# Last three tiles of a fused Mamba and feed-forward kernel: a closing section of its own, with separate buffers and banks, VectorE and GpSimd each taking 512 columns

## The chip, the cores and the metric

The kernel runs on 1 core of a Trainium2 chip. The metric is device time in microseconds (us) of one execution, as the median of several. Before the change it is 1989.81 us, the median of 3 runs (1987.98 to 1992.59).

## The reference

`x` is (8, 1024, 256) in f32. A Mamba block with a residual and a layer norm is followed by a feed-forward block with a residual and a layer norm:

```python
proj = x @ in_proj_w.T; hs, gate = proj[..., :512], proj[..., 512:]
u = silu(conv4(hs) + conv_b)
dt, Bm, Cm = rmsnorm of the three parts of u @ x_proj_w.T
dt = softplus(dt @ dt_proj_w.T + dt_proj_b)
h = exp(dt * A) * h + dt * u * Bm            # over 1024 time steps, state 16 per channel
y = (sum over the state of h * Cm + u * D) * silu(gate)
x1 = layernorm(x + y @ out_proj_w.T)
hidden = x1 @ W1 + b1                        # 1024 columns
imag = w_imag * sin(theta + 0.1 * hidden)
q = hidden + (cos(theta) * w_real + sin(theta) * w_imag) * imag * 0.1
out = layernorm(x1 + relu(q) @ W2 + b2)      # W2 is 1024 x 256
```

## The kernel before

The time axis is cut into 64 tiles (0 to 63) of 16 steps; a tile holds 16 steps of 8 sequences, 128 rows in all. Each engine's program is a Python body called for j = -9 to 69, always 16 slots t long, and written out without a hardware loop. Body j does a piece of work for tile j+k where such a tile exists (`j.on(k)`). Engines meet only through counting semaphores, and each runs its own list strictly in order.

The scan of tile j stands in body j: at each step VectorE multiplies the state by its decay (`ah<-X,dA`, L811) and adds the input (`X<-X,bs,ah`, L816), TensorE having spread the input into bank X (`spread_x`, L358). TensorE sums the state into bank Y (`c_products`, L367) four times a tile. What follows a tile's scan is done in later bodies, beside the scans of later tiles:

- VectorE multiplies by the gate (`v`, L833). TensorE transposes v into bank G2 (L420), ScalarE copies it (`vg`, L678), TensorE multiplies by the output weights (`out_proj`, L389), VectorE adds x (`r1`, L883) and takes the statistics (L852, L912). ScalarE takes the roots for both layer norms at once (`rstds`, L583 and L585), VectorE forms the shift (L902), GpSimd writes x1 (L1018). This is a round, once a body.
- Feed-forward. TensorE transposes x1 (L460), ScalarE copies it (L634), TensorE multiplies by W1 in pieces (`up`, L375) into one bank, G1; VectorE copies the first 512 hidden columns out (L906), then ScalarE the other 512 (L706), into one of two buffers `hid`. GpSimd rounds to whole turns and subtracts (`kr`, L994, L1010, L963), ScalarE takes the sine of 1024 columns (L606) into `kf`, GpSimd scales it in 8 pieces (L980) and adds the hidden columns (L986), ScalarE takes the relu (L693), TensorE multiplies by W2 in 8 blocks (`ffn_down`, L383), again into G1. VectorE adds x1 (`r2`, L838) and takes statistics; after a further round GpSimd writes the result (`ot`, L973), and the SP queue stores it in four transfers (L315).

There is one `kr`, one `kf` and one bank G1. A sine needs another function table than exp and ln, so ScalarE loads one before the sine (ACT_TABLE_LOAD at L606) and one after it (L544). In bodies 64 to 69 no scan is left; what the six bodies do is only the feed-forward of tiles 60 to 63 and the norms, in the order that the steady state has.

## Time and profile before

| | us |
|---|---|
| median of 3 runs (lowest, highest) | 1989.81 (1987.98, 1992.59) |
| the profiled execution, its own time | 1994.87 |
| its span, first to last instruction | 1993.1 |
| busy: PE, DVE, ACT, POOL | 1912.0, 1818.4, 1808.3, 1765.5 |
| mean granted clock of TensorE over the span | 0.977 of full speed |
| TensorE idle from 1940 on, at the three waits for a relu | 2.49, 4.21 and 9.68 |

PE is TensorE, DVE VectorE, ACT ScalarE, POOL GpSimd, SP the queue that issues transfers. A row of the timeline gives the start from the beginning of the span, the busy time of the merged group, engine and line, operation, what is written and read, how many, and in brackets how long the engine was idle before and who ended that. L is a line of the kernel. Matmuls in f32 are issued as two instructions each.

### The profile page before, as it was taken

To read this page: it belongs to the slowest core of one execution; us is meant where nothing else is said; L and a number is where in the kernel's file an instruction comes from. 1 tells how busy PE (TensorE), PEld (TensorE's weight loads), DVE (VectorE), ACT (ScalarE), POOL (GpSimd) and SP (SyncE) were. 2 spreads that over 40 slices of the span, in tenths; PEclk is the share of its full clock that TensorE was granted. 3 is DMA by queue.
4 is the path that set the end of the run, shared out by engine and by line. 5 is a ranking of instruction groups with operands and counts; after the bars stand their busy time and mean duration, and the time that the engine had idled before them with its cause. 6 is when DMAs were issued, how large, how long until landed. Compare 5 with 4: busy or idle time off the path is not lost.

```text
span 1993.1 us, 40109 instructions
## 1 busy us (share of the span) xinstructions
PE 1912.0 (96%) x11398; PEld 1236.4 (62%) x11398; DVE 1818.4 (91%) x4158; ACT 1808.3 (91%) x2754; POOL 1765.5 (89%) x2566
## 2 busy tenths in 40 slices
PE   4789999999999999999999999999999999999994
PEld 4445666666666666666666666666666666666553
DVE  3699999999999999999999999999999999999981
ACT  3788999999999999999999999999999999999973
POOL 5758999999999999999999999999999999998555
PEclk7799999999999999999999999999999999999997
DMA  6433243234234333423433432343243234333300
GB/s 140 82 67 64 49 80 73 62 67 79 63 60 80 68 61 73 73 64 64 80 67 60 75 73 64 64 80 67 57 77 73 64 65 79 64 56 72 73 8 11
DMA packets 92571, 134.48 MB, mean 67 GB/s; under 512 B 12669, under 2 KB 88189, under 8 KB 89022
## 3 DMA queue, kind: packets, MB, share of 16 engines
q1 hardware_dynamic: 92350, 131.92, 34.5%
q8 instruction: 92, 1.51, 0.4%
q14 instruction: 129, 1.06, 0.2%
HBM read 71.57 MB, written 58.72 MB: 65 GB/s over the span
## 4 chain that ended last, share of the span: by engine, by line
PE 87%; DVE 5%; issue 3%; ACT 2%; POOL 1%; DVEq 0%; ACTq 0%; POOLq 0%
PE G L375 16%; PE Y L367 12%; PE G L383 11%; PE X L358 11%; PE E L351 10%; PE G L389 5%; PE G L466 3%; PE G L491 3%; PE G L403 3%; PE Y L414 3%; PE Y L496 3%; PE G L475 2%; DVE X L816 2%; DVE ah L811 2%; PE G L408 1%
## 5 line engine op out<-in xcount | busy, mean ns | idle before, releaser
L816 DVE SCALAR_TENSOR_TENSOR X<-X,bs,ah 128x256 f32<-128x256 f32 (+1 forms) x1408 | 815.6, 603 | 27.3 <-PE X L358 7.3
L811 DVE TENSOR_TENSOR ah<-X,dA 128x256 f32<-128x256 f32 (+1 forms) x1408 | 721.9, 534 | 58.9 <-PE Y L367 25.8
L562 ACT ACTIVATE dA<-E 128x1024 f32<-128x1024 f32 x512 | 524.4, 1024 | 78.7 <-PE E L351 77.6
L568 ACT ACTIVATE dA<-dA 128x1024 f32<-128x1024 f32 x512 | 543.1, 1061 | 0.7
L358 PE MATMUL X<-rw,selX 96*128 96x512 bf16 x1024 | 393.0, 384 | 13.6 <-DVE ah L811 12.8
L351 PE MATMUL E<-rw,selE 96*128 96x512 bf16 x1024 | 307.1, 381 | 5.5 <-ACT dA L562 2.9
L375 PEld LDWEIGHTS G<-x1T,wf 128*128 128x128 f32 x2048 | 262.9, 191 | 51.3 <-issue 29.9
L383 PE MATMUL G<-wf,kf 128*128 128x256 f32 x1024 | 275.2, 393 | 16.4 <-ACT kf L693 16.4
L1044 POOL TENSOR_SCALAR cv<-hs,prm 128x128 f32<-128x128 f32 x768 | 277.5, 384 | 0.0
L367 PE MATMUL Y<-ah,cz 128*32 128x512 f32 x2048 | 274.3, 608 | 0.0
L375 PE MATMUL G<-x1T,wf 128*128 128x128 f32 x2048 | 269.8, 275 | 2.3 <-DVE r L838 1.2
L383 PEld LDWEIGHTS G<-wf,kf 128*128 128x128 f32 x1024 | 193.4, 194 | 123.8 <-issue 80.1
L980 POOL TENSOR_SCALAR kf<-kf,amp,turn 128x128 f32<-128x128 f32 x512 | 222.1, 449 | 42.0 <-ACT kf L606 41.9
L358 PEld LDWEIGHTS X<-rw,selX 96*128 96x128 bf16 x1024 | 104.5, 102 | 247.1 <-DVE ah L811 152.5
L351 PEld LDWEIGHTS E<-rw,selE 96*128 96x128 bf16 x1024 | 99.8, 98 | 95.0 <-issue 25.1
L986 POOL TENSOR_TENSOR kf<-kf,hid 128x1024 f32<-128x1024 f32 x64 | 151.8, 2371 | 0.4
L963 POOL TENSOR_TENSOR kr<-hid,kr 128x1024 f32<-128x1024 f32 x64 | 151.6, 2369 | 0.1
L956 POOL TENSOR_TENSOR parts<-rest,parts 128x512 bf16<-128x512 f32 x128 | 148.7, 1162 | 0.3
L375 PEld LDWEIGHTS G<-xT,win 128*128 128x128 f32 x1024 | 138.6, 198 | 16.4 <-issue 3.0
L375 PE MATMUL G<-xT,win 128*128 128x128 f32 x1024 | 139.8, 282 | 3.3 <-issue 2.1
L389 PE MATMUL G<-wo,vg 128*128 128x256 f32 x512 | 131.4, 378 | 0.2 <-ACT vg L678 0.2
L1040 POOL TENSOR_SCALAR cv<-hs,prm 128x128 f32<-128x128 f32 x256 | 112.3, 453 | 14.8 <-ACT hs L717 12.9
(151 smaller groups left out, 3316.0 us busy)
## 6 DMA issues: line engine op xcount, KB each, us to landing
row_store<-parts SPq DMA_DIRECT2D x384, 128.0 KB, 2.4
rw<-row_store SPq DMA_DIRECT2D x192, 256.0 KB, 6.4
xn<-in_x SPq DMA_DIRECT2D x256, 32.0 KB
xk<-in_x SPq DMA_DIRECT2D x256, 32.0 KB
out<-ot SPq DMA_DIRECT2D x256, 32.0 KB
wf<-in_w SPq DMA_DIRECT2D x2, 1024.0 KB, 7.5
rw<-a_parts SPq DMA_DIRECT2D x6, 256.0 KB, 7.4
win<-in_w_in SPq DMA_DIRECT2D x2, 512.0 KB, 4.7
```

Of the source, the lines that this page charges most:

```text
L351: last = T.matmul(E[:, I * i:I * (i + 1)], selE[0:ROWS, :], rw[0:ROWS, j.slot(k, 2), strip(t + i), :], start=True, stop=True)
L358: T.matmul(X[t % 2][:, :], selX[0:ROWS, :], rw[0:ROWS, j.slot(k, 2), strip(t), :], start=True, stop=True).then_inc(s_xb, 1)
L367: last = T.matmul(Y[32 * g:32 * g + 32, :], columns[:, 32 * t:32 * (t + 1)], ah[:, t % ASTEPS, :], start=(h == 0), stop=(h == 3))
L375: last = T.matmul(outp[:, P * (m - m0):P * (m - m0 + 1)], w[:, k, col0 + P * m:col0 + P * (m + 1)], rhs[:, k, :], start=(k == 0), stop=(k ...
L383: last = T.matmul(G1[:, 0:H], kf[:, b, :], wf2[:, b, :], start=(b == 0), stop=(b == MF - 1))
L389: last = T.matmul(G2[:, 0:H], vg[:, m, :], wo[:, m, :], start=(m == 0), stop=(m == MI - 1))
L562: S.activation(pair(j, k, t), E[:, :], ACT.Exp).then_inc(s_p1, 1)
L568: S.activation(pair(j, k, t), pair(j, k, t), ACT.Exp, scale=-1.0).then_inc(s_da, 1)
L811: V.tensor_tensor(ah[:, t % ASTEPS, c], X[(t - 1) % 2][:, c], dA[:, step_slot(j, 0, t), c], MUL).then_inc(s_ah, n)
L816: V.scalar_tensor_tensor(X[t % 2][:, c], X[t % 2][:, c], bs[:, j.slot(0, RING), t:t + 1], ah[:, t % ASTEPS, c], MUL, ADD).then_inc(s_h, n)
L980: last = G.tensor_scalar(kf[:, m, :], kf[:, m, :], amp[:, m:m + 1], turn0[:, m:m + 1], MUL, ADD)
L1044: last = G.tensor_scalar(by_strip(cv[:, k, m, :]), by_step(hs[:, m, c0 + B * k:c0 + B * k + P]), prow("conv_w")[:, K * m + k:K * m + k + 1 ...
```

## The change

Body 64 and those behind it are gone; in their place every engine has a hand-written `closing()`, with a = 61, b = 62, c = 63. The hidden columns of tile 62 go to the two banks E (which held the exponents of the scan), those of 63 to G1 and G0; the down products of 61, 62 and 63 go to X0, Y and G2. The turns and sines of the three tiles lie in parts of the decay buffer `dA` (only 61's turns are still in `kr`). Sine and relu are done in halves of 512 columns. The scaling and adding (`q`) is done half by VectorE and half by GpSimd, with a semaphore each. The rounding of tiles 62 and 63 moves to VectorE, as do x1 of tile 63 and the last three results. The last tile's four transfers are split between the SP queue and ScalarE's. Three blocks of tile 60's down product are put ahead of the last input spread of the scan. In ScalarE's part the roots of the round after the last scan step come after two half sines and a table load.

```diff
+        t_sin = {k: sem(f"closing_sine{k}") for k in (LAST - 2, LAST - 1, LAST)}
+        t_qv = {k: sem(f"closing_q_vector{k}") for k in t_sin}
+        t_qp = {k: sem(f"closing_q_pool{k}") for k in t_sin}
...
+        in_decays = lambda d: dA[:, d:d + 2, :].rearrange("p a b -> p (a b)").rearrange("p (m c) -> p m c", c=P)
+        t_kr = {LAST - 2: kr, LAST - 1: in_decays(6), LAST: in_decays(10)}
+        t_kf = {LAST - 2: in_decays(4), LAST - 1: in_decays(8), LAST: in_decays(0)}
+        BY_POOL = {LAST - 2: 1, LAST - 1: 0, LAST: 0}
+        ROUNDS = LAST + FIRST_ROUND + 1
...
+                    if t == 14 and j.tile(0) == LAST:
+                        first_down(j, (0, 1, 2))
...
+                c_products(Tiles(None, c), 0, 3)
+                ffn_down(Tiles(None, c), -3, (4,))
+                pe.wait_ge(s_v, TILES)
+                pe.wait_ge(s_r1, b + 1)
+                for m in range(MI):
+                    last = T.transpose(G2[:, P * m:P * (m + 1)], v[:, P * m:P * (m + 1)], ident)
+                last.then_inc(s_vT, 1)
+                ffn_down(Tiles(None, c), -3, (5,))
+                pe.wait_ge(s_vTe, TILES)
+                out_proj(Tiles(None, c), 0, (0, 1, 2, 3))
+                ffn_down(Tiles(None, c), -3, (6, 7))
+                pe.wait_ge(s_x1, b + 1)
+                pe.wait_ge(s_xkTe, TILES)
+                for k in range(MH):
+                    last = T.transpose(G0[:, P * k:P * (k + 1)], x1[:, P * k:P * (k + 1)], ident)
+                last.then_inc(s_x1T, 1)
+                pe.wait_ge(t_act[a], 1)
+                pe.wait_ge(s_ah, 2 * TS * TILES)
+                down(X[0][:, 0:H], a, (0, 1))
+                pe.wait_ge(s_x1Te, b + 1)
+                pe.wait_ge(s_p1, PAIRS * TILES)
+                up(E[:, 0:I], wf1, 0, 0, 4, x1T).then_inc(t_hm[b], 1)
+                pe.wait_ge(t_x1, 1)
+                pe.wait_ge(s_r1, TILES)
+                for k in range(MH):
+                    last = T.transpose(G2[:, P * k:P * (k + 1)], x1[:, P * k:P * (k + 1)], ident)
+                last.then_inc(s_x1T, 1)
+                up(E[:, I:2 * I], wf1, 0, 4, 8, x1T).then_inc(t_hm[b], 1)
+                pe.wait_ge(s_x1Te, TILES)
+                pe.wait_ge(s_r2, LAST - 2)
+                up(G1[:, :], wf1, 0, 0, 4, xT).then_inc(t_hm[c], 1)
+                up(G0[:, :], wf1, 0, 4, 8, xT).then_inc(t_hm[c], 1)
+                down(X[0][:, 0:H], a, (2, 3))
+                pe.wait_ge(t_act[a], 2)
+                down(X[0][:, 0:H], a, (4, 5, 6, 7))
+                pe.wait_ge(t_act[b], 1)
+                down(Y[:, 0:H], b, (0, 1, 2, 3))
+                pe.wait_ge(t_act[b], 2)
+                down(Y[:, 0:H], b, (4, 5, 6, 7))
+                pe.wait_ge(t_act[c], 1)
+                down(G2[:, 0:H], c, (0, 1, 2, 3))
+                pe.wait_ge(t_act[c], 2)
+                down(G2[:, 0:H], c, (4, 5, 6, 7))
...
+                act.wait_ge(s_f, a + 1)
+                act.wait_ge(s_ah, 2 * (TS * LAST + 6))
+                sine(a, 0)
+                sine(a, 1)
+                exp_ln_tables()
...
+                roots(0)
+                act.wait_ge(s_vT, TILES)
+                S.copy(flat(vg[:, :, :]), G2[:, :]).then_inc(s_vTe, 1)
+                relu(a, 0)
+                relu(a, 1)
+                act.wait_ge(s_x1T, b + 1)
+                act.wait_ge(s_hm, 2 * (a + 1))
+                S.copy(flat(x1T[:, :, :]), G0[:, 0:H]).then_inc(s_x1Te, 1)
+                act.wait_ge(t_b1, 1)
+                act.wait_ge(s_x1, b + 1)
+                act.wait_ge(s_ln2, LAST - 3)
+                act.wait_ge(s_shift, ROUNDS)
+                roots(1)
+                tables(SILU_SIN_SET)
...
+                sine(b, 0)
+                act.wait_ge(t_f[b], 4)
+                sine(b, 1)
+                second_hidden(c)
+                act.wait_ge(t_f[c], 2)
+                sine(c, 0)
+                relu(b, 0)
+                relu(b, 1)
+                act.wait_ge(t_f[c], 4)
+                sine(c, 1)
+                exp_ln_tables()
+                relu(c, 0)
+                act.wait_ge(t_b2, 2)
+                act.wait_ge(t_x1, 1)
+                act.wait_ge(s_shift, ROUNDS + 1)
+                roots(2)
+                relu(c, 1)
...
+                roots(4)
+                act.wait_ge(t_out, 4)
+                for g in range(2, 4):
+                    S.dma_start(out_t[bass.ds(c, 1), :, g, :, :].rearrange("n h b c -> (n h) b c"),
+                                ot[32 * g:32 * (g + 1), c % 2, :]).then_inc(m_out[c % 2], 16)
...
+                def hidden(k, h, src):
+                    dve.wait_ge(t_hm[k], h + 1)
+                    V.tensor_tensor(hid[:, k % 2, HALVES[h], :], src.rearrange("p (m c) -> p m c", c=P),
+                                    zb[:, HALVES[h]].rearrange("p (m a) -> p m a", a=1).to_broadcast([P, HALF, P]),
+                                    ADD).then_inc(t_hid[k], 1)
+                def turns(k, h):
+                    if k == c and h == 1:
+                        dve.wait_ge(t_ha, 1)
+                    else:
+                        dve.wait_ge(t_hid[k], h + 1)
+                    whole, half = hid[:, k % 2, HALVES[h], :], t_kr[k][:, HALVES[h], :]
+                    V.tensor_scalar(half, whole, ROUND, ROUND, ADD, SUB).then_inc(t_f[k], 1)
+                    dve.wait_ge(t_f[k], 2 * h + 1)
+                    V.tensor_tensor(half, whole, half, SUB).then_inc(t_f[k], 1)
+                def q(k):
+                    h = 1 - BY_POOL[k]
+                    dve.wait_ge(t_sin[k], h + 1)
+                    for m in range(HALF * h, HALF * (h + 1)):
+                        last = V.tensor_scalar(t_kf[k][:, m, :], t_kf[k][:, m, :], amp[:, m:m + 1], turn0[:, m:m + 1], MUL, ADD)
+                    last.then_inc(t_qv[k], 1)
+                    dve.wait_ge(t_qv[k], 1)
+                    half = t_kf[k][:, HALVES[h], :]
+                    V.tensor_tensor(half, half, hid[:, k % 2, HALVES[h], :], ADD).then_inc(t_qv[k], 1)
...
+                dve.wait_ge(s_c, 4 * TILES)
+                dve.wait_ge(s_vT, b + 1)
+                V.tensor_tensor(v[:, :], Y[:, :], sg[:, :], MUL).then_inc(s_v, 1)
+                shift_round(0)
+                q(a)
+                dve.wait_ge(s_o, TILES)
+                dve.wait_ge(s_x1, b + 1)
+                V.tensor_tensor(r1[:, :], G2[:, 0:H], xk[:, c % RING, :], ADD).then_inc(s_r1, 1)
+                dve.wait_ge(s_r1, TILES)
+                V.bn_stats(st1[:, 0:6], r1[:, :]).then_inc(s_q1, 1)
+                stats(st1, 0, s_q1, TILES, t_b1)
+                second_residual(LAST - 3, G1[:, 0:H], 0)
+                shift_round(1)
+                dve.wait_ge(s_shift, ROUNDS + 1)
+                dve.wait_ge(s_x1T, b + 1)
+                dve.wait_ge(s_x1b, b + 1)
+                V.tensor_scalar(x1[:, :], r1[:, :], rstd[:, 0:1], shift[:, 0:1], MUL, ADD).then_inc(t_x1, 1)
+                stats(st2, 2, s_q2, LAST - 2, t_b2)
+                hidden(b, 0, E[:, 0:I])
+                turns(b, 0)
+                hidden(b, 1, E[:, I:2 * I])
+                turns(b, 1)
+                hidden(c, 0, G1[:, :])
+                turns(c, 0)
+                q(b)
+                turns(c, 1)
+                second_residual(a, X[0][:, 0:H], 1)
+                dve.wait_ge(t_x1, 1)
+                stats(st2, 0, s_q2, a + 1, t_b2)
+                q(c)
+                shift_round(2)
+                dve.wait_ge(s_shift, ROUNDS + 2)
+                normed_out(LAST - 3, 1)
+                normed_out(a, 0)
+                second_residual(b, Y[:, 0:H], 2)
+                stats(st2, 0, s_q2, b + 1, t_b2)
+                shift_round(3)
+                dve.wait_ge(s_shift, ROUNDS + 3)
+                normed_out(b, 0)
+                second_residual(c, G2[:, 0:H], 3)
+                stats(st2, 2, s_q2, c + 1, t_b2)
+                shift_round(4)
+                dve.wait_ge(s_shift, ROUNDS + 4)
+                normed_out(c, 1)
...
-            iterations(pool, body)
+            def closing():
+                a, b, c = LAST - 2, LAST - 1, LAST
+                def q(k):
+                    h = BY_POOL[k]
+                    pool.wait_ge(t_sin[k], h + 1)
+                    alone()
+                    for m in range(HALF * h, HALF * (h + 1)):
+                        last = G.tensor_scalar(t_kf[k][:, m, :], t_kf[k][:, m, :], amp[:, m:m + 1], turn0[:, m:m + 1], MUL, ADD)
+                    last.then_inc(t_qp[k], 1)
+                    pool.wait_ge(t_qp[k], 1)
+                    half = t_kf[k][:, HALVES[h], :]
+                    G.tensor_tensor(half, half, hid[:, k % 2, HALVES[h], :], ADD).then_inc(t_qp[k], 1)
+                pool.wait_ge(s_k, 2 * (a + 1))
+                G.tensor_tensor(flat(kr[:, :, :]), flat(hid[:, a % 2, :, :]), flat(kr[:, :, :]), SUB).then_inc(s_f, 1)
+                q(a)
+                pool.wait_ge(s_shift, ROUNDS)
+                pool.wait_ge(s_x1T, a + 1)
+                pool.wait_ge(s_x1b, a + 1)
+                alone()
+                G.tensor_scalar(x1[:, :], r1[:, :], rstd[:, 0:1], shift[:, 0:1], MUL, ADD).then_inc(s_x1, 1)
+                k = LAST - 4
+                pool.wait_ge(m_out[k % 2], (k // 2) * (16 * 4) + 1)
+                alone()
+                G.tensor_scalar(ot[:, k % 2, :], r2[:, k % 2, :], rstd[:, 1:2], shift[:, 1:2], MUL, ADD).then_inc(s_ln2, 1)
+                pool.wait_ge(s_x1, b + 1)
+                G.tensor_tensor(x1b[:, b % RING, :], x1[:, :], b2_bc[:, :], ADD).then_inc(s_x1b, 1)
+                pool.wait_ge(t_x1, 1)
+                G.tensor_tensor(x1b[:, c % RING, :], x1[:, :], b2_bc[:, :], ADD).then_inc(s_x1b, 1)
+                q(b)
+                q(c)```

On GpSimd, from the second rounding operation of tile 61 on, before (`kr` is the turns, `x1` the first norm's result of tile 62):

```order
L1010 TENSOR_SCALAR kr<-kr 128x1024 [waits turns_rounded]
L1018 TENSOR_SCALAR x1<-r1,rstd,shift 128x256 [waits x1b_ready,ln_shifts,x1T_ready]
L963 TENSOR_TENSOR kr<-hid,kr 128x1024 [waits turns_rounded]
L973 TENSOR_SCALAR ot<-r2,rstd,shift 128x256 [waits ln_shifts,out_stored1]
L980 TENSOR_SCALAR kf<-kf,amp,turn0 128x128 [waits sine_ready]
```

and now:

```order
L1294 TENSOR_SCALAR kr<-kr 128x1024 [waits turns_rounded]
L1347 TENSOR_TENSOR kr<-hid,kr 128x1024 [waits turns_rounded]
L1340 TENSOR_SCALAR dA<-dA,amp,turn0 128x128 [waits closing_sine61]
L1340 TENSOR_SCALAR dA<-dA,amp,turn0 128x128 x3
L1344 TENSOR_TENSOR dA<-dA,hid 128x512 [waits closing_q_pool61]
L1353 TENSOR_SCALAR x1<-r1,rstd,shift 128x256 [waits x1b_ready,ln_shifts,x1T_ready]
L1357 TENSOR_SCALAR ot<-r2,rstd,shift 128x256 [waits out_stored1]
```

The subtraction for tile 61 no longer stands behind x1 of tile 62; x1 of tile 62 now stands behind half of tile 61's q.

On TensorE, behind the last transposes of x1 (tile 63), before:

```order
L375 MATMUL G1<-x1T,wf1 128x128 [waits r2_ready,x1T_copied]
L375 MATMUL G1<-x1T,wf1 128x128 x7
L375 MATMUL G1<-x1T,wf1 128x128 [waits first_hidden_copied]
L375 MATMUL G1<-x1T,wf1 128x128 x7
L383 MATMUL G1<-wf2,kf 128x256 [waits hs_copied,r2_ready,second_hidden_copied,act_ready]
L383 MATMUL G1<-wf2,kf 128x256 x7
```

and now, from the first product of tile 62 on:

```order
L407 MATMUL E<-x1T,wf1 128x128 [waits rate_ready,x1T_copied]
L407 MATMUL E<-x1T,wf1 128x128 x7
L608 MATMUL G2<-cst,x1 128x128 [waits r1_ready,closing_x1]
L608 MATMUL G2<-cst,x1 128x128
L407 MATMUL E<-x1T,wf1 128x128 x8
L407 MATMUL G1<-xT,wf1 128x128 [waits r2_ready,x1T_copied]
L407 MATMUL G1<-xT,wf1 128x128 x7
L407 MATMUL G0<-xT,wf1 128x128 x8
L579 MATMUL X0<-wf2,dA 128x256 x2
L579 MATMUL X0<-wf2,dA 128x256 [waits closing_act61]
L579 MATMUL X0<-wf2,dA 128x256 x3
L579 MATMUL Y<-wf2,dA 128x256 [waits closing_act62]
```

Before, the up product of tile 63 (the first four rows) and the down product of 62 (the last two) use G1 one after the other, and 63's down product follows in two more rows like these. Now the up products of 62 (in E) and of 63 (in G1 and G0) follow one another, and the rest of 61's down product (X0) and those of 62 (Y) and 63 (G2) stand behind both.

On ScalarE, from the relu of tile 60 on, before:

```order
L693 ACTIVATE kf<-kf 128x1024 [waits q_ready]
L583 ACTIVATE rstd<-var,eps 128x5 [waits norms_applied,ln2_ready,dt_normed,x1_ready,ln_shifts,xd_reduced,rstd_ready,ln2_stats,ln1_stats]
L585 ACTIVATE rstd<-rstd 128x5 [waits variance_ln]
L634 COPY x1T<-G2 128x256 [waits hidden_ready,x1T_ready]
L606 ACT_TABLE_LOAD [waits ffn_ready]
L606 ACTIVATE kf<-kr 128x1024 [waits turns_reduced]
```

and now:

```order
L789 ACTIVATE kf<-kf 128x1024 [waits q_ready]
L824 ACT_TABLE_LOAD [waits ah_ready]
L824 ACTIVATE dA<-kr 128x512 [waits turns_reduced]
L824 ACTIVATE dA<-kr 128x512
L637 ACT_TABLE_LOAD
L833 ACTIVATE rstd<-var,eps 128x5 [waits x1_ready,ln_shifts,ln2_ready,ln2_stats,ln1_stats]
L835 ACTIVATE rstd<-rstd 128x5 [waits variance_ln]
L856 COPY vg<-G2 128x512 [waits vT_ready]
```

The sine of tile 61 moved ahead of the roots and of the copy of vg, and no longer waits for tile 60's down product (`ffn_ready`).

## Rows read from the trace of the kernel before

**Rows 1.** Chain that ended last, the period of one tile: start us, us, engine, tile, line.

```profile
1954.78 1.07 ACT kf L606
1956.05 3.47 POOL kf L980 x8
1959.60 2.35 POOL kf L986
...
1970.61 1.07 ACT kf L606
...
1978.92 6.78 PE G L383 x16
```

**Rows 2.** Stretches: window, length, busy us (count) of PE, PEld, DVE, ACT, POOL, granted clock, DMA.

```profile
1934.50:1993.10 58.60, 32.46 (x148) 25.57 (x140) 8.15 (x26) 20.88 (x37) 33.73 (x43) 0.76 0.04 12
...
1948.00:1950.00 2.00, 1.98 (x5) 1.62 (x6) 0.17 (x1) 0.37 (x2) 2.00 (x3) 0.50 0.00 0
```

**Rows 3.** Timeline of TensorE at the end of the last scan and behind it.

```profile
1931.88 0.39 PE L358 MATMUL X<-rw,selX 96*128 96x512 bf16 x1 [1.32 <-DVE ah L811]
...
1934.26 1.07 PE L367 MATMUL Y<-ah,cz 128*32 128x512 f32 x8
1935.26 2.43 PE L383 MATMUL G<-wf,kf 128*128 128x256 f32 x10
...
1938.94 2.02 PE L375 MATMUL G<-x1T,wf 128*128 128x128 f32 x16 [0.61 <-DVE r L838]
1940.80 0.60 PE L420 MATMUL G<-cst,v 128*128 128x128 f32 x4
...
1943.64 1.89 PE L389 MATMUL G<-wo,vg 128*128 128x256 f32 x8
```

**Rows 4.** Timeline of ScalarE, the same stretch.

```profile
1929.12 1.07 ACT L693 ACTIVATE kf<-kf 128x1024 f32<-128x1024 f32 x1
1934.65 0.30 ACT L583 ACTIVATE rstd<-var,eps 128x5 f32<-128x5 f32 x1 [4.46 <-DVE var L912]
...
1940.79 1.28 ACT L544 ACT_TABLE_LOAD   x1
1942.08 0.59 ACT L678 COPY vg<-G 128x512 f32<-128x512 f32 x1
```

**Rows 5.** Timeline of GpSimd, the same stretch.

```profile
1930.20 1.05 POOL L1010 TENSOR_SCALAR kr<-kr 128x1024 f32<-128x1024 f32 x1
...
1936.14 2.35 POOL L963 TENSOR_TENSOR kr<-hid,kr 128x1024 f32<-128x1024 f32 x1
```

**Rows 6.** The page's groups: GpSimd's prices: count, busy us, mean ns.

```profile
L980 POOL TENSOR_SCALAR kf<-kf,amp,turn 128x128 f32<-128x128 f32 x512 | 222.1, 449 | 42.0 <-ACT kf L606 41.9
...
L956 POOL TENSOR_TENSOR parts<-rest,parts 128x512 bf16<-128x512 f32 x128 | 148.7, 1162 | 0.3
```

**Rows 7.** Timeline of VectorE in the set-up: operations on SBUF alone, GpSimd idle.

```profile
9.06 0.68 DVE L765 TENSOR_TENSOR rest<-rest,a_parts 16x512 f32<-16x512 f32 x1
...
12.99 1.25 DVE L779 TENSOR_SCALAR diagD<-cst,prm 128x128 f32<-128x128 f32 x4
...
19.43 0.51 DVE L791 TENSOR_SCALAR wdt<-wdt,prm 64x512 f32<-64x512 f32 x1
```

**Rows 8.** Timeline beside a long GpSimd operation, then line L896: ns min/median/max.

```profile
1852.83 2.47 POOL L963 TENSOR_TENSOR kr<-hid,kr 128x1024 f32<-128x1024 f32 x1
...
1853.66 1.78 DVE L896 SCALAR_TENSOR_TENSOR lc<-xd,rstd,maskC 128x128 f32<-128x128 f32 x1
...
L896 DVE SCALAR_TENSOR_TENSOR lc<-xd,rstd,maskC x64: 336/706/1785, 35.8 to 1853.7; 128x128 f32<-128x128 f32 x64
```

**Rows 9.** Timeline of the end: VectorE, GpSimd, the SP queue.

```profile
1985.72 0.42 DVE L838 TENSOR_TENSOR r<-G,x1b 128x256 f32<-128x256 f32 x1 [6.23 <-PE G L383]
...
1987.97 0.56 POOL L973 TENSOR_SCALAR ot<-r,rstd,shift 128x256 f32<-128x256 f32 x1 [7.69 <-DVE shift L902]
...
1988.56 2.57 SPq L315 DMA_DIRECT2D out<-ot  x4
```

134 lines of the change are left out of this document (118 added, 16 removed).

## The prediction

> **What bounds the kernel now.** I read the chain that ended last first, then the stretches of its end, then the timelines of the four engines from 1929 us on. During the scans nearly all of the chain is VectorE's two operations a step and TensorE's work beside them, and nothing there is touched. The last scan is over by 1934.5; the remaining 58.6 us, 3% of the span, are all that the change can reach. The reader is to see in [rows 1] that this end is a chain of one tile after another: sine 1.07 (with a table load on either side), scaling on GpSimd 3.47, adding 2.35, relu 1.07 [rows 4], down product, and then the next tile's sine. The sines of 62 and 63 start at 1954.78 and 1970.61, 15.8 us apart. One bank G1 and one `kf` force this: the next sine waits for the last down product. In the whole stretch no engine is full: TensorE works 32.46 of 58.60 us, VectorE 8.15, ScalarE 20.88, GpSimd 33.73 [rows 2]. And TensorE pays twice for waiting: its mean granted clock is 0.76 there, and after the idle stretch from 1945.5 it is 0.50, which is 1.2 of 2.4 GHz [rows 2]. The last down product takes 6.78 us for 16 instructions [rows 1], 0.42 each, where ten before the idle stretches take 2.26 from their start to the next group, 0.226 each [rows 3].
>
> **The change, priced.** I walk the new order from the last steps of the scan, each duration from a row.
>
> *The scan.* Three blocks of tile 60's down product now stand ahead of the last spread. They need the relu that ends at 1930.19 [rows 4], six instructions take 1.4, and the spread was due at 1931.88 [rows 3]: 0 to 0.1 us. They take half a microsecond out of the way of the last sum into Y, which had started at 1934.26 and can now start at 1933.7 and end at 1934.77. VectorE's v (0.68, as a 512-column operation in [rows 7]; the hidden copies too) ends at 1935.5, the four transposes (0.60, [rows 3]) at 1936.1.
>
> *ScalarE's new order.* GpSimd ends the rounding at 1931.22 and no longer does x1 of tile 62 first, so the subtraction (2.35) ends at 1933.6 instead of 1938.49 [rows 5]. The two half sines end at 1934.7. A half is taken at 0.59, the time of the 512-column copy [rows 4]; the bounds are half of 1.07 and 0.7. Then the table load, 1.28, ends at 1936.0, the roots (0.30 and 0.21, [rows 4] has the first) at 1936.6, 1.4 later than before. That wait holds up VectorE's shift and x1 of tile 62, needed only at 1940. The copy of vg ends at 1937.2; it is the late one of its inputs, by 0.5.
>
> *TensorE from there*, at 0.226 for a down instruction, 1.86 for an up half (1938.94 to 1940.80) and 1.89 for the output product [rows 3]: output product to 1939.1; last two blocks of 60 (0.9) 1940.0; transposes 0.3, two blocks of 61 (0.9) 1941.3; first up half of 62 1943.1; transposes, second half 1945.4; up of 63, two halves, 1949.1; six blocks of 61 (2.7) 1951.85; all of 62 (3.6) 1955.45. What it waits for should be there: x1 of 62 at 1938.5 (GpSimd has half of 61's q first: four scalings at 0.45 and 1.16, [rows 6]), 61's first relu at about 1940, x1 of 63 some 3 us behind the output product.
>
> *The last tile's chain*, VectorE in order: first half of 62's hidden columns at 1943.1, rounding 0.51 and subtracting 0.68 [rows 7]; the second half from 1945.4, then 63's first half from 1947.3, so that 63's first turns are ready at 1949.25. Here GpSimd runs 62's half of q (1945.9 to 1948.8). VectorE's operations of this kind with two inputs in SBUF do not run beside it for free: the row of `lc` took 1.78 instead of 0.34 to 0.71, and ended with GpSimd's subtraction at 1855.30 [rows 8]. I add 0.95 for two such waits: 1950.2. q of 62 (four at 0.22 to 0.31 [rows 7], taken at 0.23, and 0.68) to 1951.85, 63's second turns to 1953.5 with one more wait, the sine to 1954.2, table load to 1955.5, first relu (0.59) to 1956.1. TensorE so waits 0.7 us, and the down product of 63 ends at 1956.1 + 3.6 = 1959.8. Its second half needs the relu of 1957.4, in time.
>
> The rule of the Trainium skill on "SBUF — State Buffer", section "Who interferes with whom", is that GpSimd shares one port pair with VectorE, that the later one waits for the whole instruction, and that tensor_scalar on SBUF data counts as well as an operation with two SBUF inputs. The trace agrees for the two-input kind [rows 8]; no row has a tensor_scalar beside GpSimd. By the rule VectorE's fourteen roundings and scalings can wait too, up to 0.45 each beside a scaling; if seven of 63's and 62's do, that is 3 us on the path and 1965.3, where the rows alone give 1962.3. It is rival A below.
>
> *The end.* Before, 2.83 us lie between the last down product (1985.70) and the end of `ot`, with GpSimd's `ot` at 0.56 after 0.2 of hand-over [rows 9]; VectorE does it in about 0.3, so 2.5: 1962.3. Four transfers took 2.57 to issue and 1.97 more to the end of the span; two each on two queues take 1.28 + 1.97, so 1965.6. Whether ScalarE's queue issues as fast is not shown; from 0 to 1.3 us more.
>
> Sum: 1993.1 - 1965.6 = 27.5 us. The profiled execution took 1994.87 in all, 1.77 around its span; with that it becomes 1967.4. It lies 5 us above the median of the runs shown, and above their highest; the difference is in its other 1930 us as far as I can tell, and I take the saving over unchanged: 1989.81 - 27.5 = 1962.3.
>
> Of the 27.5 us, the clock gives 3.2 in the last down product (6.78 to 3.6) and less in the two ahead of it; the halved q gives about 3 a tile where it is waited for; the rest is one tile's TensorE work beside another's sine and q.
>
> ScalarE's four table loads: by the Trainium skill, "ScalarE: Activation LUTs", section "What ACT_TABLE_LOAD costs", each carries about 1.38 us of drain beside its 1.28. Here the copy after the load starts at 1942.08, 0.01 after its end [rows 4]; by the page the two loads on the path would add 2.8 us, to 1965.1, and I go by the row.
>
> **Rivals.**
> *A, the two engines get in each other's way.* VectorE has some 21 operations in the closing part that read SBUF twice or scale in place, GpSimd 12 of its own. If most of 62's and 63's meet a GpSimd operation and wait 0.45 to 1.16, VectorE's chain for 63 slips by 3 to 7 us; TensorE already waits 0.7 us for this chain, so the end slips by as much: 1965.3 to 1969.3. For it: [rows 8]. Against: GpSimd's halves are 3 us each, with waits for a sine between them.
> *B, no such waits.* Then 63's relu is ready at 1954.6 and the down product follows at 1955.45: 0.7 less, and with v, copy and halves at their lower bounds some 3 us less: 1959.
> *C, the clock falls anyway.* The clock of 0.50 [rows 2] came behind an idle stretch of 2.5 us (1945.53 to the next down product at 1948.0). My walk has none over 0.7. If one arises before 62's down product, its 16 and 63's 16 instructions cost 0.42 instead of 0.226: 6.2 us, 1968.5; from the up products on, 7.4 more, 1976.
> *D, slower.* The three tiles still go one after another because some wait in one of the lists closes the circle (the up product of 63 held by ScalarE's copy, which stands behind relus that wait for q), and TensorE is at 1.2 GHz throughout. A tile then costs up 7.4, hidden and turns 1.9, sine and load 1.9, q 3.0, relu 0.6, down 6.8, together 21.6; three from 1940.0 on, and 5.8 for the end, give 2010.6, 17.5 more than before: 2007. It decides from 15.8 us a tile. Against it: up of both tiles stands ahead of every wait for a relu of 62.
> *E, the wait only moves* to TensorE: 32.46 us of work at the old clock, all in a row from 1934.5, and 5.8 for the end give a span of 1972.8 and 1969.5 as the time; no change at all has no mechanism here that I can price.
>
> **Chances.** Forecast (1959.5 to 1965) 0.57; A 0.20; B 0.08; C and E 0.11; D 0.03; nothing 0.01. Own spread of the runs 2 us either way. The time is 1962.3. The range holds B's lower end and A's and C's middle: 1957 to 1973. A difference under 0.2% (4 us) can't be told from none; faster 0.95, same 0.02, slower 0.03.
>
> **What would show it.** In the profile after: the scan's last VectorE operation still near 1934.6; no idle stretch of TensorE over 1 us between 1937 and its last matmul, granted clock 1.00 in all windows there, 16 down instructions in 3.6 to 3.8; last matmul near 1960; VectorE's `ot` 2.5 after it, the span's end 3.3 after that. Step by step wrong would be: VectorE's in-place scalings at over 0.5 each (A), a table load followed by a gap of 1.4, ScalarE's two transfers ending after SP's, a window with clock 0.50 (C). The whole is wrong if TensorE waits for a relu for more than 2 us in two places.

## The result: 1966.92 us, and where the 22.9 us came from

The changed kernel takes 1966.92 us (median of 4 runs, 1966.54 to 1969.44) where the kernel before takes 1989.8 on the same chip (1987.98 to 1992.59): a ratio of 0.9884, 95% interval 0.9871 to 0.9897. That is 22.9 us less; the forecast was 27.5 less and 1962.3. The profiled executions, which the forecast's sum goes by, took 1994.87 and 1969.44 in all (spans 1993.1 and 1967.6), 25.4 apart.

The two spans can't be compared as they stand, since the last scan ends at another moment in each execution. I therefore read every profile from the end of the scan's last operation on VectorE: 1934.54 before, 1933.24 after (1932.48 + 0.76). From there to the end of the span it is 58.6 us before and 34.4 after, 24.2 less. The other 1.3 us lie in the first 182 us: VectorE's 81st multiplication by the decay starts at 182.46 before and 181.12 after, and its last one 1750.5 later in both. In that early stretch the granted clock differs from one execution to the next, whatever the kernel (before, and e6 below, columns as in [rows 2]):

```profile
100.00:200.00 100.00, 92.26 (x505) 51.09 (x498) 91.47 (x202) 86.89 (x134) 66.66 (x97) 0.93 0.35 65
100.00:200.00 100.00, 90.83 (x532) 51.80 (x525) 95.29 (x210) 90.96 (x139) 71.14 (x109) 1.00 0.38 68
```

With 0.93 there the scan ends at 1934.54 (before) and 1934.87 (e2), with 0.95 at 1933.24 (changed), with 1.00 at 1930.11 (e6) and 1930.80 (e7). Differences of a few us between the times of these kernels can come from there alone.

One execution of e11 below, the profiled one, ran at a granted clock of 0.84 and took 2196.38 us; its time is left out, and of its profile only a stretch without matmuls is read.

First the stretch behind the scan, from 1.3 us after its end, in the same columns as [rows 2]. The changed kernel:

```profile
1934.50:1967.60 33.10, 22.34 (x134) 19.37 (x134) 21.98 (x51) 13.50 (x30) 14.10 (x18) 0.91 0.07 21
1952.00:1955.00 3.00, 2.00 (x9) 1.44 (x8) 2.80 (x8) 2.78 (x5) 1.89 (x3) 1.00 0.00 0
```

The granted clock is 1.00 also in the second window, in which TensorE stands idle for 1 us; the 0.91 of the first is a mean that takes in the 9 us without matmuls at its end. VectorE works 21.98 us here instead of 8.15, GpSimd 14.10 instead of 33.73. TensorE's timeline of the changed kernel (its line 428 is the output product, 407 an up product, 579 a down product):

```profile
...
1935.97 1.99 PE L428 MATMUL G<-wo,vg 128*128 128x256 f32 x8 [0.46 <-ACT vg L856]
1939.15 1.13 PE L579 MATMUL X<-wf,dA 128*128 128x256 f32 x4
1940.12 1.95 PE L407 MATMUL E<-x1T,wf 128*128 128x128 f32 x16
...
1943.91 3.74 PE L407 MATMUL G<-xT,wf 128*128 128x128 f32 x32
1947.48 2.76 PE L579 MATMUL X<-wf,dA 128*128 128x256 f32 x12
1950.07 3.62 PE L579 MATMUL Y<-wf,dA 128*128 128x256 f32 x16
1954.69 3.72 PE L579 MATMUL G<-wf,dA 128*128 128x256 f32 x16 [1.00 <-ACT dA L830]
```

Up and down products of three tiles follow each other, and the last down product takes 3.72 us, where 16 such instructions took 6.78 in [rows 1]. TensorE's only wait of more than half a microsecond is the 1.00 for the first relu of tile 63. The last matmul ends at 1958.41, 25.2 after the scan. From there on the kernel needs 9.2 us more, and that is where the forecast was off. VectorE, SP's queue and ScalarE at the end of the changed kernel:

```profile
1955.66 0.74 DVE L1156 TENSOR_SCALAR ot<-r,rstd,shift 128x256 f32<-128x256 f32 x2
1960.26 0.41 DVE L1156 TENSOR_SCALAR ot<-r,rstd,shift 128x256 f32<-128x256 f32 x1 [1.97 <-DMA out<-ot]
1960.59 0.42 DVE L1145 TENSOR_TENSOR r<-G,x1b 128x256 f32<-128x256 f32 x1
1962.89 0.41 DVE L1156 TENSOR_SCALAR ot<-r,rstd,shift 128x256 f32<-128x256 f32 x1 [0.33 <-DMA out<-ot]
1956.10 9.18 SPq L360 DMA_DIRECT2D out<-ot  x14
1963.34 2.12 ACTq L900 DMA_DIRECT2D out<-ot  x2
```

The results of 60 and 61 are written together at 1955.66. Then SP issues fourteen stores back to back (four each of 60, 61 and 62, two of 63), 9.18 / 14 = 0.66 each, to 1965.28. VectorE's result of 62 waits 1.97 for the stores of 60 to leave the buffer, and the residual of 63 stands behind it: it starts at 1960.59, 2.2 after the matmul that it needs. So the last result is written 4.9 behind the last matmul, and ScalarE's two stores end at 1965.46, 0.2 after SP's. (VectorE writes the results of four tiles here, 60 to 63.)

Up to the last matmul the kernel needed 51.2 us before and 25.2 now; from there to the end of the span 7.4 before and 9.2 now. The saving is 26.0 less 1.8.

### The profile page after: what moved, and what is told of

Read it like the earlier page. It is cut to its first block, busy times and chain, and to the rows that moved or that the text cites. A ratio compares the mean times of both kernels' runs of the same rounds, so it can differ in the third digit from the quotient of the medians.

```text
span 1967.6 us, 40071 instructions
## 1 busy us (share of the span) xinstructions
PE 1903.4 (97%) x11398; PEld 1231.3 (63%) x11398; DVE 1832.5 (93%) x4186; ACT 1804.2 (92%) x2750; POOL 1749.2 (89%) x2543
## 3 DMA queue, kind: packets, MB, share of 16 engines
q14 instruction: 128, 1.05, 0.2%
## 4 chain that ended last, share of the span: by engine, by line
PE 87%; DVE 6%; issue 3%; ACT 2%; POOL 0%; SPq 0%; DVEq 0%; DMA 0%; ACTq 0%; POOLq 0%
PE G L407 16%; PE Y L399 11%; PE X L390 11%; PE G L415 10%; PE E L383 10%; PE G L428 5%; PE G L507 3%; PE G L532 3%; PE G L442 3%; PE Y L453 3%; PE Y L537 3%; PE G L516 2%; DVE X L996 2%; DVE ah L991 2%; PE G L447 1%
## 5 line engine op out<-in xcount | busy, mean ns | idle before, releaser
L383 PE MATMUL E<-rw,selE 96*128 96x512 bf16 x1024 | 306.9, 381 | 5.6 <-ACT dA L658 2.9
L407 PEld LDWEIGHTS G<-x1T,wf 128*128 128x128 f32 x1984 | 255.5, 191 | 47.8 <-issue 29.9
L407 PE MATMUL G<-x1T,wf 128*128 128x128 f32 x1984 | 261.7, 275 | 0.0
L415 PE MATMUL G<-wf,kf 128*128 128x256 f32 x976 | 257.3, 385 | 0.0
L415 PEld LDWEIGHTS G<-wf,kf 128*128 128x128 f32 x976 | 179.6, 189 | 103.4 <-issue 80.1
L1264 POOL TENSOR_SCALAR kf<-kf,amp,turn 128x128 f32<-128x128 f32 x488 | 211.8, 452 | 30.8 <-ACT kf L702 30.7
L383 PEld LDWEIGHTS E<-rw,selE 96*128 96x128 bf16 x1024 | 99.8, 98 | 95.1 <-issue 25.3
L407 PEld LDWEIGHTS G<-xT,win 128*128 128x128 f32 x1024 | 139.1, 199 | 16.1 <-issue 2.8
L1240 POOL TENSOR_TENSOR parts<-rest,parts 128x512 bf16<-128x512 f32 x128 | 148.8, 1162 | 0.3
L1270 POOL TENSOR_TENSOR kf<-kf,hid 128x1024 f32<-128x1024 f32 x61 | 145.0, 2377 | 0.2
L1247 POOL TENSOR_TENSOR kr<-hid,kr 128x1024 f32<-128x1024 f32 x61 | 144.5, 2369 | 0.0
L407 PE MATMUL G<-xT,win 128*128 128x128 f32 x1024 | 140.3, 283 | 3.1 <-issue 1.9
L428 PE MATMUL G<-wo,vg 128*128 128x256 f32 x512 | 131.5, 378 | 0.5 <-ACT vg L856 0.5
```

The costliest lines, as they stand in the source:

```text
L383: last = T.matmul(E[:, I * i:I * (i + 1)], selE[0:ROWS, :], rw[0:ROWS, j.slot(k, 2), strip(t + i), :], start=True, stop=True)
L407: last = T.matmul(outp[:, P * (m - m0):P * (m - m0 + 1)], w[:, k, col0 + P * m:col0 + P * (m + 1)], rhs[:, k, :], start=(k == 0), stop=(k ...
L415: last = T.matmul(G1[:, 0:H], kf[:, b, :], wf2[:, b, :], start=(b == 0), stop=(b == MF - 1))
L428: last = T.matmul(G2[:, 0:H], vg[:, m, :], wo[:, m, :], start=(m == 0), stop=(m == MI - 1))
L1264: last = G.tensor_scalar(kf[:, m, :], kf[:, m, :], amp[:, m:m + 1], turn0[:, m:m + 1], MUL, ADD)
```

## The experiments

"After the scan" means after the end of VectorE's last scan operation in the same profile; "behind" means after the last matmul. Times are medians; the kernel before had 1989.31 beside e1 to e4 (1986.67 to 1993.99), 1993.04 beside e5 to e7 (1989.52 to 1996.09), 1989.06 beside e8 to e10 (1987.09 to 1994.26) and 1991.84 beside e11 and e12 (1988.03 to 1993.01).

| kernel | time | last matmul after the scan | last result behind | span end behind | span end after the scan |
|---|---|---|---|---|---|
| before | 1989.8 | 51.2 | 2.8 | 7.4 | 58.6 |
| changed | 1966.92 | 25.2 | 4.9 | 9.2 | 34.4 |
| e7, changed again | 1966.98 | 25.3 | 4.9 | 9.2 | 34.5 |
| e1, own result buffer | 1970.56 | 25.3 | 2.7 | 8.8 | 34.1 |
| e2, early result of 60 | 1965.56 | 25.3 | 2.5 | 6.6 | 31.9 |
| e5, both | 1966.97 | 25.3 | 2.5 | 6.6 | 31.9 |
| e6, both, six stores on GpSimd | 1964.27 | 25.3 | 2.5 | 6.6 | 31.9 |
| e11, last tile's stores on three queues | 1965.45 | | | | |
| e12, e6 again | 1964.72 | 25.3 | 2.5 | 6.6 | 31.9 |
| e3, q all on GpSimd | 1971.7 | 29.5 | 3.3 | 7.7 | 37.1 |
| e10, q all on VectorE | 1970.93 | 27.1 | 5.0 | 9.3 | 36.4 |
| e9, no half of q of 62 on GpSimd | 1966.47 | 24.6 | 4.6 | 8.9 | 33.6 |
| e8, down of 61 ahead of up of 63 | 1968.38 | 28.3 | 3.5 | 7.9 | 36.2 |
| e4, before with TensorE filled | 1986.94 | 44.2 | 2.8 | 7.4 | 51.5 |

### The end: e1, e2, e5, e6, e11

**e1, a buffer of their own for the results of 62 and 63.**

```diff
+ot_own = sb("ot_own", [P, 2, H])
+result = lambda k: (ot if k < LAST - 1 else ot_own)[:, k % 2, :]
-dve.wait_ge(m_out[k % 2], ...)          # in normed_out
+if k < LAST - 1: dve.wait_ge(m_out[k % 2], ...)
```

> The changed kernel, but the results of tiles 62 and 63 go to two buffers of their own, so VectorE no longer waits for a landed store. In the changed kernel the last matmul ends 25.2 us after the last scan step and the span 9.2 us after that, where 5.8 had been forecast. Theory Q (the SP queue bounds the end): fourteen stores of 0.66 us each start at 1956.1 and are issued one after another whatever VectorE does, so VectorE's ot of 63 comes about 2.3 us sooner (2.5 after the last matmul instead of 4.9) and the span hardly moves: 0 to 0.7 us less. Rival W (the wait for the landed store bounds it): the end comes 2.3 us sooner, about 1964.6 us in the median.

Measured: 1970.56 us (1966.24 to 1971.68). The last result now stands 2.7 behind the last matmul instead of 4.9, yet the span ends 8.8 behind it. SP's queue:

```profile
1957.38 5.22 SPq L362 DMA_DIRECT2D out<-ot  x8
1962.65 3.92 SPq L362 DMA_DIRECT2D out<-ot_own  x6
```

All fourteen stores are still back to back and end at 1966.57, the last of all: theory Q holds, with 0.4 us less, and W falls. The wait for the buffer and SP's queue end within 0.4 us of each other in the changed kernel; taking away the one leaves the other. (The time is 3.6 above the changed kernel's though the stretch behind the scan is 0.3 shorter; the scan ended at 1934.36 in this profile, and the four runs spread over 5.4 us.)

**e2, tile 60's roots, result and stores ahead of the sine tables**, some 13 us earlier; nothing else is changed.

```diff
 roots(1)
+act.wait_ge(t_b2, 1); act.wait_ge(t_x1, 1); act.wait_ge(s_shift, ROUNDS + 1)
+roots(2)
 tables(SILU_SIN_SET)
...
+shift_round(2); dve.wait_ge(s_shift, ROUNDS + 2)     # VectorE, ahead of hidden(b, 0)
+normed_out(LAST - 3, 1)
```

> The changed kernel, but ScalarE takes the roots for tile 60 once more by themselves right after x1 of tile 63 and before the sine's table load, and VectorE writes tile 60's result there, so that its four stores leave at about 1942 instead of 1956 and tile 62's result finds its buffer free. Theory Q (SP's queue) and W both gain here: ten stores instead of fourteen are left at 1956, tile 62's ot does not wait; ot of 63 2.5 to 2.8 after the last matmul, the span's end 5.8 to 6.5 after it instead of 9.2: 2.7 to 3.4 us less, median near 1964. Rival: the extra roots and ot push the sine and the hidden columns of 62 back by 0.3 to 0.6 us, TensorE ends as much later and 0.5 of the gain is lost. If the SP queue were not the matter at all, no change beyond the 0.2 us of one shorter wait.

Measured: 1965.56 us (1963.97 to 1968.58). The span ends 6.6 behind the last matmul, 31.9 after the scan; the last matmul is not later. VectorE needs no buffer wait any more and ScalarE ends last, 0.2 behind SP:

```profile
1959.80 0.41 DVE L1160 TENSOR_SCALAR ot<-r,rstd,shift 128x256 f32<-128x256 f32 x1
1960.24 0.42 DVE L1149 TENSOR_TENSOR r<-G,x1b 128x256 f32<-128x256 f32 x1
1962.26 0.41 DVE L1160 TENSOR_SCALAR ot<-r,rstd,shift 128x256 f32<-128x256 f32 x1
1962.70 1.93 ACTq L904 DMA_DIRECT2D out<-ot  x2
```

The result ends at 1962.67, 2.47 behind the last matmul: the 2.5 that the forecast had.

**e5, both edits; e6, both and six stores issued by GpSimd** (four of 61, two of 62).

```diff
 # GpSimd, behind q(c)
+for k, strips in ((a, (0, 1, 2, 3)), (b, (2, 3))):
+    pool.wait_ge(t_out, k - LAST + 4)
+    for g in strips: G.dma_start(out_t[...], result(k)[32 * g:32 * (g + 1), :])
```

> Both earlier edits of the end together: tile 60's roots, result and stores ahead of the sine tables, and a buffer of their own for the results of 62 and 63. Theory Q (what is left of the end is the issuing of stores on SP's queue, 0.66 us each): with 60's four stores long issued, SP has ten stores from about 21.5 us after the scan's end; the four of 62 no longer wait for a buffer; the span ends 6.0 to 6.6 us after the last matmul (6.6 with the early result alone, 8.8 with the own buffer alone, 9.2 in the changed kernel), so 31.3 to 32 after the scan's end, and the time 2 to 3 us under the changed kernel's. Rival W (the buffer is what is left): the two edits add up, 6.2 or less after the last matmul. Rival N (the last result is bound by its own two hand-overs, roots and stores): exactly the 6.6 of the early result alone.

> As the run with both edits, and six of the last ten stores (four of 61, two of 62) issued by GpSimd, which has no work left by then. Theory Q: SP is free when the last result is written, its two stores are issued 1.3 us behind it and the span ends about 5.8 to 6.1 after the last matmul, up to 0.5 less than with both edits. Rival G (GpSimd's queue is slower or its stores land late): its stores are issued at 1 us or more each, the span ends at the same place or up to 1.5 us later. Rival A2 (ScalarE's two stores, 1.9 to 2.1 us in the profiles so far, end last in any case): no difference at all.

> The changed kernel again, as the yardstick for the two runs beside it: 1966.9 us within 1.5, span end 9.2 within 0.3 after the last matmul, 34.4 after the scan's end. If both edits of the end help, they stand 2 to 3 us below this one.

Measured: 1966.97 us (1964.15 to 1968.19) and 1964.27 (1963.8 to 1967.28), both with exactly the 6.6 of e2. Neither the buffer nor a free SP queue adds anything once 60 is early; rivals N and A2 were right. e7, the changed kernel beside them, had 1966.98 (1966.87 to 1967.39), and its profile repeats the first one: 9.2 behind, 34.5 after the scan. With SP nearly empty, the end of e6 is ScalarE's issuing, to 1960.05 while SP is done at 1959.21, and 1.95 more to the end of the span:

```profile
1957.50 0.41 DVE L1165 TENSOR_SCALAR ot_own<-r,rstd,shift 128x256 f32<-128x256 f32 x1
1955.54 3.67 SPq L363 DMA_DIRECT2D out<-ot_own  x4
1957.94 2.11 ACTq L908 DMA_DIRECT2D out<-ot_own  x2
1953.42 2.52 POOL L1378 DMA_DIRECT2D out<-ot  x4 [2.42 <-DVE ot L1165]
```

**e11, the last tile's stores on three queues, beside e12, which is e6 again.**

```diff
-for k, strips in ((a, (0, 1, 2, 3)), (b, (2, 3))):
+for k, strips in ((a, (0, 1, 2, 3)), (b, (2, 3)), (c, (3,))):
-for g in range(2, 4):      # ScalarE's two stores of tile 63
+for g in (2,):
```

> As the run with six stores on GpSimd's queue, and of the last tile's four stores only one is left to ScalarE and one goes to GpSimd: two on SP, one on ScalarE, one on GpSimd. Theory F (what is left of the end is the time in which the last result's stores are issued, 1.9 to 2.1 us on ScalarE for two, then 2.0 to landing): SP's two take 1.3 and are now last, the span ends 5.8 to 6.0 after the last matmul instead of 6.6 and 31.2 after the scan's end instead of 31.9. Rival G (a store from GpSimd lands later than the others or is issued at 0.63 with a start of its own): 6.4 or more, nothing gained. Against the changed kernel 3 us less.

> The run with six stores on GpSimd's queue again, beside the one with the last tile's stores on three queues: 6.6 from the last matmul to the span's end, 31.9 from the scan's end; time within 1.5 us of 1964.3 if that run's median was no accident of the scan part.

Measured: e11 1965.45 us (three runs, 1963.62 to 1965.79), e12 1964.72 (1964.48 to 1970.77). In e11's profile what follows the last result:

```profile
2190.75 0.41 DVE L1165 TENSOR_SCALAR ot_own<-r,rstd,shift 128x256 f32<-128x256 f32 x1
2188.00 4.46 SPq L363 DMA_DIRECT2D out<-ot_own  x4
2191.20 1.44 ACTq L908 DMA_DIRECT2D out<-ot_own  x1
2191.46 0.59 POOL L1378 DMA_DIRECT2D out<-ot_own  x1 [1.90 <-DVE ot_own L1165]
```

The result ends at 2191.16 and the span at 2194.6: 3.44, against 4.12 in e12 (1958.78 to 1962.9) and 4.09 in e6. Theory F has its size, 0.7, though not its detail: ScalarE's single store took 1.44 to issue and still ended last, 0.2 behind SP. This one profile is all that shows it: the times can't tell 0.7 from nothing.

### The port, and whose half q is: e9, e3, e10

**e9, GpSimd's half of q of 62 left out.**

```diff
-q(b)                           # GpSimd
+pool.wait_ge(t_sin[b], 1)
+pool.sem_inc(t_qp[b], 2)
```

> The changed kernel without GpSimd's half of q of tile 62 (four scalings and the addition are left out; that half keeps its sine only). What GpSimd has beside VectorE's work between 1944.9 and 1949.2 is gone. Theory P (the two engines share a port, VectorE's scaling in place waits for a whole GpSimd scaling): VectorE's two subtractions there take 0.69 instead of 0.82, its four scalings of 62 take 1.35 instead of 2.07, GpSimd's own scalings of 63 still 3 us because VectorE is beside them; 63's second sine comes 1 us earlier, the last matmul 0.4 to 1.0 earlier, 24.2 to 24.8 after the scan's end. Rival I (the long scalings have another reason, such as data just written by ScalarE): VectorE's scalings of 62 stay at 2.0. Rival A (such waits are worth 3 us on the path): last matmul 22 to 23 after the scan's end, or as early as TensorE's own work lets it.

Measured: 1966.47 us (1965.9 to 1967.41); last matmul 24.6 after the scan. VectorE's q of 62 and the subtraction ahead of it, in the changed kernel:

```profile
1945.30 0.82 DVE L1122 TENSOR_TENSOR dA<-hid,dA 128x512 f32<-128x512 f32 x1
...
1946.75 0.43 DVE L1120 TENSOR_SCALAR dA<-hid 128x512 f32<-128x512 f32 x1
1947.22 0.82 DVE L1122 TENSOR_TENSOR dA<-hid,dA 128x512 f32<-128x512 f32 x1
1947.96 2.07 DVE L1128 TENSOR_SCALAR dA<-dA,amp,turn 128x128 f32<-128x128 f32 x4
```

and in e9, without anything beside them on GpSimd:

```profile
1945.11 0.43 DVE L1120 TENSOR_SCALAR dA<-hid 128x512 f32<-128x512 f32 x1
1945.57 0.69 DVE L1122 TENSOR_TENSOR dA<-hid,dA 128x512 f32<-128x512 f32 x1
1946.18 1.11 DVE L1128 TENSOR_SCALAR dA<-dA,amp,turn 128x128 f32<-128x128 f32 x4
```

The four scalings fall from 2.07 to 1.11, the subtraction from 0.82 to 0.69; the rounding is 0.43 in both. That GpSimd's instructions stretch VectorE's is so shown, and I falls; P's estimate for GpSimd's own scalings of 63 missed, 2.36 instead of 3. Both engines lose time. In the changed kernel, shortest, median and longest in ns of eight scalings of 62 and 63 on each engine:

```profile
L1340 POOL TENSOR_SCALAR dA<-dA,amp,turn x8: 449/686/1161, 1944.9 to 1952.2; 128x128 f32<-128x128 f32 x8
L1128 DVE TENSOR_SCALAR dA<-dA,amp,turn x8: 334/336/1296, 1948.0 to 1954.5; 128x128 f32<-128x128 f32 x8
```

The first of VectorE's four starts beside GpSimd's addition and ends 0.08 behind it, both times: 1949.26 after 1949.18 for tile 62, 1954.05 after 1953.97 for 63, so it lasts as long as that instruction of the other engine does. GpSimd's four take up to 3.07, where four alone take 1.74 (e3).

But without all that for tile 62, the last matmul is only 0.6 earlier: rival A's 3 us on the path are not there. Why it is not more can be read from the wait that ends last ahead of the first relu of 63. In the changed kernel:

```profile
1952.55 1.28 ACT L637 ACT_TABLE_LOAD   x1
1952.71 1.26 POOL L1344 TENSOR_TENSOR dA<-dA,hid 128x512 f32<-128x512 f32 x1
1954.00 0.63 ACT L830 ACTIVATE dA<-dA 128x512 f32<-128x512 f32 x1 [0.17 <-POOL dA L1344]
```

and in e9:

```profile
1951.77 0.63 ACT L830 ACTIVATE dA<-dA 128x512 f32<-128x512 f32 x1 [0.59 <-POOL dA L1344]
```

The relu needs the table load, which stands at the end of VectorE's chain, and GpSimd's half of q of 63. In the changed kernel GpSimd is the later one by 0.14. In e9 the table load ends 0.96 sooner after the scan, GpSimd's half only 0.54, and the relu goes by GpSimd. TensorE's wait for it is 0.28 instead of 1.00. With no wait at all the last matmul could come 1.0 us sooner and no more, so that all collisions together cost the path some 0.6 to 1.0; rival B had put this part at 0.7.

**e3, q by GpSimd alone, and e10, by VectorE alone**, both halves of the three tiles.

```diff
-q(a) ... q(b) ... q(c)         # VectorE (e10: GpSimd)
-q(a) ... q(b), q(c)            # GpSimd (e10: VectorE)
+q(a, 0), q(a, 1) ... q(b, 0), q(b, 1), q(c, 0), q(c, 1)
```

> The changed kernel, but q (scaling and adding) of tiles 61 to 63 is done by GpSimd alone in two halves; VectorE does none of it. Tells what the sharing of q is worth. Theory L (the two engines hold each other up, so the sharing is worth little): VectorE's twelve scalings took 6.2 us where twelve at 0.27 would take 3.2, and GpSimd's 7.5 instead of 5.3; without VectorE's share the second turns of 63 are ready 2 us sooner, GpSimd's scalings fall back to 0.45 each, and the last matmul comes only 0.3 to 1 us later. Rival S (as my forecast had it, the halved q is worth about 3 us a tile where it is waited for): the last matmul 3 us or more later.

> The changed kernel with q of all three tiles by VectorE alone, both halves. Theory S (sharing is worth a few us in all; alone the two do not disturb each other): VectorE's scalings all at 0.334, 1.35 a half, six halves; its half and the other together 4.1 a tile; 63's q starts about 1 us later than in the changed kernel and takes 4.1: its first relu is ready at 1956.6 instead of 1954.7 and the second at 1958.7: last matmul 27.2 to 27.8 after the scan's end instead of 25.2. Rival E (collisions cost as much as the sharing gives): 25.2 to 25.8. Rival L (a half of q is worth 3 a tile): 31 or more.

Measured: e3 1971.7 us and 29.5 after the scan, 4.3 later than shared; e10 1970.93 us and 27.1, 1.9 later. TensorE's waits in e3, the first for x1 of 62, which stands behind both halves of q of 61 on GpSimd, the others for relus:

```profile
1941.04 0.44 PE L598 MATMUL G<-cst,x 128*128 128x128 f32 x2 [1.21 <-POOL x L1352]
...
1955.60 1.99 PE L580 MATMUL Y<-wf,dA 128*128 128x256 f32 x8 [1.58 <-ACT dA L831]
1958.67 1.99 PE L580 MATMUL G<-wf,dA 128*128 128x256 f32 x8 [1.07 <-ACT dA L831]
1961.73 1.99 PE L580 MATMUL G<-wf,dA 128*128 128x256 f32 x8 [1.07 <-ACT dA L831]
```

In e10 VectorE's fours take 1.08 to 1.11 for 62 and 63, and TensorE waits 1.91 for the relu of 63. In e3 theory L falls and rival S comes true in its number, but for three tiles together; e10 comes within 0.1 of theory S, and E and L fall. So sharing is worth 4.3 us over GpSimd alone and 1.9 over VectorE alone, in all, not 3 a tile.

### TensorE's order and its clock: e8, e4

**e8, the last six blocks of 61's down product ahead of both up halves of 63.**

```diff
-up(G1[:, :], wf1, 0, 0, 4, xT); up(G0[:, :], wf1, 0, 4, 8, xT)
 down(X[0][:, 0:H], a, (2, 3))
 pe.wait_ge(t_act[a], 2)
 down(X[0][:, 0:H], a, (4, 5, 6, 7))
+up(G1[:, :], wf1, 0, 0, 4, xT); up(G0[:, :], wf1, 0, 4, 8, xT)
```

> The changed kernel with the last six blocks of 61's down product ahead of both up products of 63 (instead of behind them). Theory O (63's up product must stand ahead, since VectorE's chain for 63 needs it): TensorE's first up half of 63 ends about 1948.5 in the changed kernel's times instead of 1945.8; VectorE waits some 2.5 us ahead of 63's first hidden columns, and all behind it, q of 62 too, is 2.5 later: TensorE waits about 2 us for a relu of 62 and 1 for one of 63, last matmul 27.5 to 28 after the scan's end instead of 25.2. Rival N: VectorE's chain has slack or gains it back without GpSimd beside it: 25.2 to 25.8. Rival C: the wait lets the granted clock fall, up to 3.1 us more for the sixteen instructions of 62 or 63: 30 to 31.

Measured: 1968.38 us (1968.16 to 1970.12); last matmul 28.3 after the scan, 3.1 later. TensorE's timeline:

```profile
1943.77 3.73 PE L407 MATMUL G<-xT,wf 128*128 128x128 f32 x32
1949.78 5.41 PE L579 MATMUL Y<-wf,dA 128*128 128x256 f32 x16 [2.27 <-ACT dA L830]
1955.02 3.62 PE L579 MATMUL G<-wf,dA 128*128 128x256 f32 x16
```

and the window with its clock, in the columns of [rows 2]:

```profile
1950.00:1954.00 4.00, 4.00 (x13) 3.31 (x13) 3.80 (x9) 2.98 (x6) 3.02 (x5) 0.65 0.00 0
```

Theories O and C both come true in part. VectorE's first hidden columns of 63 waited 2.37 for the up product, TensorE then 2.27 for a relu of 62, and behind that idle time the clock was 0.65 and the sixteen instructions took 5.41 instead of 3.62: 1.8 of the 3.1 us are clock. The span's end gave 1.3 back (7.9 behind the last matmul), since the stores had more time. Here the order keeps TensorE's waits short, and with them the clock.

**e4, the kernel before with 2, 4 and 9 unused 512-column matmuls into Y while TensorE waits for the relus of 61, 62 and 63.**

```diff
+if j.tile(0) >= TILES:          # TensorE, ahead of the down product's waits
+    for i in range({TILES: 2, TILES + 1: 4, TILES + 2: 9}[j.tile(0)]):
+        T.matmul(Y[:, :], ident, wf1[:, 0, 0:I], start=True, stop=True)
```

> The kernel before the change, with 2, 4 and 9 matmuls of 512 columns that nobody reads (into bank Y) put into TensorE's three waits for a relu behind the last scan. They only keep the engine busy. Tells the clock's share of the 25 us from the overlap's. Theory: the granted clock stays at 1.00, the down products of 61, 62 and 63 take 3.2 (14 instructions), 3.6 and 3.6 instead of 4.7, 6.2 and 6.8, so the end comes 7.3 us sooner, median about 1982.5. Rival: the clock was nothing and only the chain counts: no change, or slower by what the matmuls overrun the waits. Rival: the clock is most of the gain: 15 us or more.

Measured: 1986.94 us (1984.43 to 1989.92, 10 runs), ratio 0.9989 [0.998, 0.9998]; the span ends 51.5 after the scan, 7.1 less than before. The fillers and the two later down products:

```profile
1958.39 3.60 PE L532 MATMUL Y<-wf,cst 128*128 128x512 f32 x8
1962.75 3.72 PE L383 MATMUL G<-wf,kf 128*128 128x256 f32 x16 [0.76 <-ACT kf L696]
1966.31 7.89 PE L532 MATMUL Y<-wf,cst 128*128 128x512 f32 x18
1976.12 3.72 PE L383 MATMUL G<-wf,kf 128*128 128x256 f32 x16 [1.93 <-ACT kf L696]
```

The three down products take 3.29, 3.72 and 3.72 instead of 4.73, 6.16 and 6.77: 6.9 us of the 7.1. So of the 24.2 us that the change takes out behind the scan, by these profiles, about 7 are the clock's and about 17 the work of one tile beside another's.

In the time e4 gained 2.4, where 7.3 had been expected. The profiled execution of the kernel before was a long one, 1993.1; 34 runs of it beside the experiments have spans from 1984.9 to 1994.3, median 1987.8. The shortest span of each kernel, less its stretch behind the scan, gives a scan's end of 1930.1 to 1930.8 for e4 and the kernels with the closing part (1932.0 for e10; e11's profile can't serve), and the earliest in a profile is 1930.1. For the kernel before it gives 1984.9 - 58.6 = 1926.3, which no profile comes near. So in its short executions the end must have taken some 4 us less than 58.6, an estimate, as none of them has a profile. Between shortest spans e4 gains 3.0 (1984.9 to 1981.9) and the change 17.2 more (to 1964.7): the overlap's 17 stands, and the clock's share is 3 us in such an execution and 7 in the profiled one.

## Why the prediction was right, and the step that missed

**Scan's end to last matmul: right.** The forecast had 25.3 us and the trace 25.2. After the scan, forecast and measured: last sum into Y 0.3 and 0.4; v 1.0 and 1.1; half sines 0.2 and 0.35; table load 1.5 and 1.65; copy of vg 2.7 and 2.7; output product 4.6 and 4.7; two blocks of 61 6.8 and 7.0; both up halves of 62 10.9 and 10.8; up of 63 14.6 and 14.4; 61's down product 17.35 and 17.0; 62's 20.95 and 20.45; first relu of 63 21.6 and 21.4. TensorE's predicted wait for that relu was 0.7, measured 1.00. Inside it errors cancel, which is luck: four scalings in a row take 1.11 alone on VectorE, not 4 x 0.23 = 0.92, and the matmuls up to 62's down product took 0.5 less than my sum. The path also ended otherwise than I had it: VectorE's chain to the table load was ready at 1953.83, and the relu started at 1954.00 behind GpSimd's half of q of 63, which the forecast had as 3 us long and off the path. It took 4.4, from 1949.56 to 1953.97.

**The end: the step that failed.** The forecast gave 5.8 us from the last matmul to the end of the span, and it took 9.2. The step priced the last tile's own hand-overs (2.5, which e2 reproduces) and its own stores (1.28 + 1.97), as if the queue and the buffer were free. The results of 60 and 61 are written only at 1955.66, because their roots stand behind the first relu of 63, and fourteen stores at 0.66 each do not fit between then and the forecast's end: 2.6 us, which e2 took out whole by moving four of them away. The other term is ScalarE's queue, "from 0 to 1.3 us more", which the forecast named and did not add: from the last result to the span's end e2, e5 and e6 take 4.1 instead of 3.25, with 1.93 to 2.11 for two stores in place of 1.28. Together 3.4; 9.2 - 3.4 = 5.8, the forecast's end. Its own sign for this, ScalarE's two transfers ending after SP's, is in the profile.

**The saving.** Forecast 27.5; less the 3.4 at the end, the trace shows 24.2 behind the scan. The profiled executions differ by 25.4 because of 1.3 us in their first 182 us, the medians by 22.9. The forecast took the saving against one long profile of the kernel before over to the medians: in thirteen profiles the scan's end lay between 1930.1 and 1935.7, and the end of the kernel before is shorter in its short runs (e4). That step carries an error of 2 us or more by itself.

**The clock.** Named at 3.2 for the last down product and less in the two ahead of it: 3.06 (6.78 to 3.72), and 6.9 in all between the profiles (e4); in short executions about 3 in all.

**The halved q.** "About 3 a tile where it is waited for" was mis-sized: 4.3 for three tiles (e3). Only TensorE's waits count, and e3's four come to 4.93 against 1.00.

**Rival A.** The mechanism is there, as the rule of the Trainium skill's page "SBUF — State Buffer", section "Who interferes with whom", has it for tensor_scalar as well: e9 shows 2.07 against 1.11 with GpSimd's instructions taken away. That the reason is a shared port, no run here shows apart. The sign "over 0.5 each" came (2.07 for four). The price of 3 to 7 us on the path did not: 0.6 for tile 62's and 1.0 at most for all, since the forecast's 0.95 plus one more wait already held most of it.

**Rivals B, C, D, E.** B needed the path to be free of waits: even e9 has 24.6, not 22. C did not happen in the changed kernel and did in e8, behind 2.27 us of idle time, at 1.8 us. D and E: both up products of 63 stand ahead of every wait for a relu of 62, no circle closed, and the clock was 1.00 up to the last matmul.

**Table loads.** The Trainium skill, "ScalarE: Activation LUTs", "What ACT_TABLE_LOAD costs", adds about 1.38 us of drain to each. In the changed kernel the roots start 0.01 after the load's end:

```profile
1932.44 1.15 ACT L824 ACTIVATE dA<-kr 128x512 f32<-128x512 f32 x2 [2.24 <-POOL kr L1347]
1933.61 1.28 ACT L637 ACT_TABLE_LOAD   x1
1934.90 0.30 ACT L833 ACTIVATE rstd<-var,eps 128x5 f32<-128x5 f32 x1
```

and the load starts 0.02 after the sine. The measurement decides: 1.28 was right here.

**Which kernel is best.** e6 has the lowest medians (1964.27 and 1964.72; all eight runs 1963.8 to 1970.77) against 1966.92 and 1966.98 of the changed kernel, and a span's end 2.5 earlier after the scan; ratios to before 0.9859 [0.9842, 0.9877] and 0.9875 [0.9855, 0.9895]. By the profile the gain comes from the early result of 60 alone. e5, with the same end, had 1966.97, so by the medians the gain is likely, and not shown beyond the scatter. The shortest spans fit it: 1962.2 (e2), 1962.3 (e5), 1962.0 (e6) and 1962.7 (e12) against 1964.7 and 1965.1 of the changed kernel.

## What to carry to other kernels

Forecast the end of a program as a queue, not as one tile's chain: count every store that becomes ready in the last ten microseconds, multiply by the issue time that the trace shows, and ask what held the earlier results back. Where a long wait of TensorE is followed by a low clock, an order of work that shortens the wait pays twice, so price an order also by what follows its longest idle stretch. When two engines share a tile's work, price the halves of both, as the later one decides. And compare profiles from a common event, here the scan's last operation, before reading a difference of 2 us into a change; ask of the one profile of the kernel before whether its length is a usual one.

## What the runs showed of the hardware

- A store of 32 KB takes 0.66 us of SP's queue (14 in 9.18), 0.63 of GpSimd's (4 in 2.52), and on ScalarE's 1.90 to 2.15 for two and 1.44 for one. The Trainium skill, "DMA: Bandwidth & Descriptors", "Issuing engines are not separate DMA queues", says that issuing from several engines saves only the sequencers' time, usually small beside the transfer. The trace agrees with the first part; the saving in e11's one profile, 0.7 us, was a third of ScalarE's issue time for two stores, and with fourteen stores in a row the issue time was the bound.
- VectorE's rounding of 512 columns (two constants) took 0.43 with GpSimd's scalings beside it and 0.43 alone, while the subtraction went from 0.69 to 0.82 and one scaling in four from 0.33 to 1.30, ending 0.08 behind GpSimd's addition. GpSimd's scalings stretched from 0.449 to 0.69 in the median, so GpSimd loses as well.
- TensorE's clock did not fall in the changed kernel's idle 1.00 us (1.00 in that window), nor in e3's 1.58, e10's 1.91 or e4's 1.93, behind which instructions still took 0.23 to 0.25 each; behind e8's 2.27 it was 0.65 over 4 us.
- The granted clock of the first 200 us differs between executions of the same work (0.93 to 1.00 from 100 to 200 us), and the scan's end with it (1934.5 to 1930.1).
